# Expert slots transposed in 32x32 blocks by VectorE instead of by TensorE

**Profile.** One profiled execution on the slowest core, in us unless ns is written; L12 is line 12 of the kernel. 1 busy time (PEld: TensorE's weight loads), 2 busy tenths in 40 slices (PEclk: granted clock), 3 DMA queues, 4 the chain that ended last, 5 costly groups with the idle time before them and its releaser, 6 DMA issues.

```text
span 312.6 us, 8198 instructions
## 1 busy us (share of the span) xinstructions
PE 253.1 (81%) x3225; PEld 212.4 (68%) x3225; DVE 170.5 (55%) x434; ACT 81.4 (26%) x179; POOL 154.3 (49%) x171
## 2 busy tenths in 40 slices
PE   0399768995989986967989999999999999998000
PEld 0259334654478776856879989999999999997000
DVE  7993874452335687762364445454544454544094
ACT  4533523221222001100323243242333333341000
POOL 4837527777777777200035446463464635545300
PEclk9999998998699999997899999999999999999655
DMA  5995688969798878586967677786877879761398
GB/s 179 412 374 102 137 172 186 225 161 205 180 218 222 192 198 220 163 276 161 93 172 258 222 247 251 257 254 215 274 239 247 264 231 289 224 200 44 127 380 323
DMA packets 90197, 68.76 MB, mean 220 GB/s; under 512 B 65216, under 2 KB 74944, under 8 KB 90160
## 3 DMA queue, kind: packets, MB, share of 16 engines
q1 hardware_dynamic: 75648, 54.88, 62.6%
q0 software_dynamic: 4320, 9.15, 8.3%
q10 hardware_dynamic: 10192, 4.21, 5.6%
HBM read 43.61 MB, written 24.61 MB: 218 GB/s over the span
## 4 chain that ended last, share of the span: by engine, by line
PE 59%; DMA 13%; DVE 9%; SPq 6%; ACTq 5%; issue 4%; ACT 2%; POOL 1%; POOLq 0%; DVEq 0%
PE ps L989 19%; PE ps L998 19%; PE ps L875 5%; PE ps L860 5%; PE ps L893 4%; ACTq L484 4%; DMA vb<-ybuf 3%; DMA o_heads<-on 3%; DMA stage<-slots 3%; PE ps L849 2%; PE ps L979 2%; DMA qkv<-stage 2%; SPq L286 2%; DMA vb<-qkv 1%; ACT stage L461 1%
## 5 line engine op out<-in xcount | busy, mean ns | idle before, releaser
L441 POOL DMA_INDIRECT ybuf<-ex,dst_of x71 | 68.0, 957 | 96.4 <-DVE ex L815 82.3
L417 POOL DMA_INDIRECT slots<-xrow,slot x64 | 61.6, 963 | 24.7 <-issue 19.2
L989 PE MATMUL ps<-dif,wb 128*128 128x256 f32 (+1 forms) x320 | 70.6, 364 | 1.8 <-DVE xrow L787 1.2
L998 PE MATMUL ps<-wb,xrow 128*128 128x128 f32 x568 | 69.8, 275 | 0.0
L998 PEld LDWEIGHTS ps<-wb,xrow 128*128 128x128 f32 x568 | 66.6, 192 | 0.7
L989 PEld LDWEIGHTS ps<-dif,wb 128*128 128x128 f32 x320 | 54.5, 194 | 8.4 <-issue 2.1
L556 ACT ACTIVATE xrow<-ps,wb 128x256 f32<-128x256 f32 (+1 forms) x80 | 31.7, 447 | 83.6 <-PE ps L989 83.6
L787 DVE TENSOR_SCALAR xrow<-ps,wb 128x256 f32<-128x256 f32 (+1 forms) x80 | 32.6, 450 | 32.1 <-PE ps L989 32.1
L893 PE MATMUL ps<-vb,etz 128*32 128x72 f32 x1024 | 34.2, 302 | 5.4 <-DVE etz L739 2.8
L893 PEld LDWEIGHTS ps<-vb,etz 128*32 128x32 f32 x1024 | 31.8, 127 | 9.7 <-DVE etz L739 6.9
L875 PE MATMUL ps<-qk 64*32 64x128 f32 x1024 | 32.7, 394 | 4.5 <-ACT stage L464 3.1
(11 more groups left out here) (124 smaller groups left out, 196.4 us busy)
## 6 DMA issues: line engine op xcount, KB each, us to landing
wb<-in_wpack SPq DMA_DIRECT2D x40, 578.0 KB, 4.2
slots<-xg SPq DMA_DIRECT2D x1, 4795.0 KB, 20.6
qkv<-stage SPq DMA_DIRECT2D x17, 256.0 KB
qk<-qkv SPq DMA_DIRECT2D x64, 64.0 KB
vb<-ybuf SPq DMA_DIRECT2D x8, 512.0 KB, 6.8
xg<-slots SPq DMA_DIRECT2D x31, 128.0 KB, 4.2
xt<-in_x SPq DMA_DIRECT2D x4, 512.0 KB, 6.8
vb<-qkv ACTq DMA_DIRECT2D x64, 32.0 KB
```

The source lines that it names most:

```text
L417: pool.indirect_dma_start(out=slots, out_offset=bass.IndirectOffsetOnAxis(ap=slot[:, k, t:t + 1], axis=0), in_=xrow[:, t, :], in_offset=No ...
L441: pool.indirect_dma_start(out=ybuf, out_offset=bass.IndirectOffsetOnAxis(ap=dst_of[:, at + n:at + n + 1], axis=0), in_=ys[:, u % RING, n, ...
L989: mm(p_h[j][:, 0:n], wb[:, r, w1_at + j * P:w1_at + (j + 1) * P], xgT[:, r, 0:n], start=True, stop=True).then_inc(h_mm, 1)
L998: last = mm(p_y[u % 2][:, n * DM:(n + 1) * DM], hT[:, r, j, n * P:(n + 1) * P], wb[:, r, w2_at + j * DM:w2_at + (j + 1) * DM], start=(j == ...
```

**Starting point.**

| what | value |
|---|---|
| time, median of 3 runs | 313.78 us (312.04 to 314.29) |
| the profiled execution: its time / its span | 314.31 us / 312.6 us |
| busy share of the span, TensorE / VectorE / ScalarE / GpSimd | 81% / 55% / 26% / 49% |
| TensorE busy, 200 to 280 us | 80.0 of 80 us, granted clock 1.00 |
| VectorE busy, 200 to 280 us | 39.1 of 80 us |
| DMA engines' mean busy share, 200 to 280 us | 0.79 |
| first steady tile to last expert matmul | 158.2 to 286.2 us |
| VectorE transpose of 128x512 elements in the attention part (x16) | 711 ns each |
| TensorE transpose of the slots, line 979, from 170 to 290 us (x60) | 273 ns each |
| ScalarE copy of the transposed slots, line 549 (x40) | 349 ns each |

**Computes.**

```python
def _L0_attn_ref(x, Wq, Wk, Wv, Wfc):
    Q = (x @ Wq.T).reshape(b, s, h, hd)          # h = 16, hd = 8; K and V likewise
    scores = jnp.einsum('bshd,bstd->bsht', Q, K) / math.sqrt(hd)
    attn = jax.nn.softmax(scores, axis=-1)
    out = jnp.einsum('bsht,bstd->bshd', attn, V).reshape(b, s, dm)
    return out @ Wfc.T

def _L0_ffn_ref(x, W1, b1, W2, b2, Wg, bg):      # C = 128, 8 experts, 512 hidden
    gate_scores = jax.nn.softmax(jnp.einsum('btc,ce->bte', x, Wg) + bg, axis=-1)
    h = jax.nn.relu(jnp.einsum('btc,ech->bteh', x, W1) + b1)
    expert_out = jnp.einsum('bteh,ehc->btec', h, W2) + b2
    topk_scores, topk_idx = jax.lax.top_k(gate_scores, TOP_K)   # TOP_K = 2
    top_probs = jax.nn.softmax(topk_scores, axis=-1)
    sel = jnp.take_along_axis(expert_out, topk_idx[..., None], axis=2)
    return jnp.sum(sel * top_probs[..., None], axis=2)

xn = _layernorm(x, axis=-1)                      # x is (4, 1024, 128) float32
x = x + _L0_attn_ref(xn, ...) + _L0_ffn_ref(xn, ...)
```

**Modification.** The rows of a tile are loaded in four DMAs of 32 features each. They land so that partition 32j+p holds, for each group of 32 rows, the features 32j to 32j+31 of its row p; VectorE's transpose, which works within 32x32 blocks, then gives `xgT` directly. TensorE's transposes and ScalarE's copies go away. VectorE transposes tile u+2 between `hidden(u)` and `outputs(u-1)`. The nine tiles of one block move from the first nine rounds of the ring to the last nine, so that tile 39 has one block.

```diff
         def blocks(u):
-            if u % RING == RING - 1 and u // RING < SINGLE_TILES:
-                return PAIR_BLOCKS + u // RING, 1
-            return SH * (u - min(u // RING, SINGLE_TILES)), SH
+            n = u // RING - (NU // RING - SINGLE_TILES)
+            if u % RING == RING - 1 and n >= 0:
+                return PAIR_BLOCKS + n, 1
+            return SH * (u - max(n, 0)), SH
...
+        slots_b = slots.rearrange("(n p) c -> p n c", p=32)
...
             def load_slots(u):
                 r, (at, n) = u % RING, blocks(u)
-                at_least(sp, xg_tr, u - RING + 1)
-                sp.dma_start(xg[:, r, 0:n], slots_v[:, at:at + n, 0:DM]).then_inc(xg_in[r], 16)
+                at_least(sp, xgT_ready, u - RING + 1)
+                for j in range(4):
+                    sp.dma_start(xg[32 * j:32 * j + 32, r, 0:n].rearrange("p n (i c) -> p (n i) c", c=32),
+                                 slots_b[:, 4 * at:4 * (at + n), 32 * j:32 * j + 32]).then_inc(xg_in[r], 16)
...
-            def copy_slots(u):
-                act.wait_ge(xg_tr, u + 1)
-                at_least(act, h_mm, HB * (u - RING + 1))
-                n = blocks(u)[1] * P
-                nc.scalar.copy(xgT[:, u % RING, 0:n], p_x[:, 0:n]).then_inc(xgT_ready, 1)
...
-            copy_slots(0)
             for u in range(NU):
                 hidden(u)
-                if u + 1 < NU:
-                    copy_slots(u + 1)
...
+            def transpose_slots(u):
+                r, n = u % RING, blocks(u)[1] * P
+                dve.wait_ge(xg_in[r], 64 * (u // RING + 1))
+                at_least(dve, h_mm, HB * (u - RING + 1))
+                v.transpose(xgT[:, r, 0:n], xg[:, r, 0:blocks(u)[1]].rearrange("p n c -> p (n c)")).then_inc(xgT_ready, 1)
+
+            dve.wait_ge(ex_ready, 2 * NC)
+            transpose_slots(0)
             add_attention(NC - 3)
             normalise(NC - 1)
+            transpose_slots(1)
...
             hidden(0)
             slot_weights()
+            transpose_slots(2)
             dve.wait_ge(dst_ready, 1)
             add_attention(NC - 2)
             for u in range(1, NU):
                 hidden(u)
+                if u + 2 < NU and u > 0:
+                    transpose_slots(u + 2)
                 outputs(u - 1)
...
-            def transpose_slots(u):
-                r = u % RING
-                pe.wait_ge(xg_in[r], 16 * (u // RING + 1))
-                at_least(pe, xgT_ready, u)
-                for n in range(blocks(u)[1]):
-                    last = nc.tensor.transpose(p_x[:, n * P:(n + 1) * P], xg[:, r, n, 0:DM], ident[:])
-                last.then_inc(xg_tr, 1)
...
-            transpose_slots(0)
             hidden(0)
-            transpose_slots(1)
             project_heads(NC - 2)
             for u in range(1, NU):
                 hidden(u)
-                if u + 1 < NU:
-                    transpose_slots(u + 1)
                 outputs(u - 1)
```

More of the change, by code:

```diff
@@ L147, in build @@
         p_d = bank[6]
-        p_x, p_y = bank[0], [bank[1], bank[7]]
+        p_y = [bank[1], bank[7]]
         even, odd = range(0, HB, 2), range(1, HB, 2)
@@ L213, in build @@
         xg_in = sems("xg_in", RING)
-        xg_tr = sem("xg_tr")
         xgT_ready = sem("xgT_ready")
```

**After the run.** The kernel now needs 2.3% more time.

The changed kernel took 322.63 us (median of 4 runs, 319.15 to 324.61), the kernel before beside it 313.96 us (4 runs, 312.04 to 314.29). The ratio is 1.0227, 95% interval 1.0165 to 1.0289. The change made the kernel slower by about 7 us; the interval leaves open whether by more than 2%. The ratio compares undisturbed executions only (320.89 and 319.15 us of the changed kernel), and so is smaller than the quotient of the medians; the profiled executions of the changed kernel (324.38 us) and of the experiments e1 and e4 (313.37 and 324.47 us) are slower ones, with times by stage that are about 2% too long at most. The profiled span was 322.6 us against 312.6 before.

A forecast was written before the change was run, and what follows sets the result against it. TensorE set the pace before; after the change, the two-tile slot-load loop was to set it. 313.8 + 8 (loop) + 2.6 (head) - 1.0 (end) = 323.4 us, shaded to 321 us, range 306 to 335.

The forecast's parts named there:

- this loop of 6.7 to 7.7 us: Expert stage: bias add, slot issues, landing, transpose and next bias add close over two tiles, 3.35 to 3.85 us a tile.
- The forecast term, 8 us net: Expert stage, 36 tiles: the slot loop costs 2.5 to 20 us more, likeliest 8, with nothing gained from removing transposes.
- The four issues: Slot loads: one issue of 0.43 us becomes four, all on SyncE, so the last piece starts 1.4 us later.
- The gain of 7.5 us: Expert stage: 71 transposes taken off TensorE are worth about 7.5 us, at 0.21 us for two; forecast as not gained.
- 1,024 packets instead of 256: Slot loads: the last piece has more packets, with the DMA engines already 79% busy; no separate time was given.
- Six further issues ahead of the metadata load: Head of the expert stage: two tiles load before the metadata, six more issues of 0.43 us each, 2.6 us lost.
- One scatter less: End of the kernel: a last tile of one block has one scatter less behind it, 1.0 us gained.
- The 2.4 us taken off: Whole forecast: the sum of 323.4 us was shaded to 321, as small pieces may land sooner than 3.5 us.

The follow-up runs named there:

- e1: The changed kernel with a tile's slots loaded by one DMA instead of four, still 1,024 packets of 128 B, other values: 309.55 us, ratio 0.9925 to the kernel before.
- e4: The changed kernel with the expert metadata loaded ahead of the slots of tiles 0 and 1 instead of behind them: 319.7 us, ratio 1.0243 to the kernel before.

**Why the kernel became slower, and where the prediction held.**

The main cause is that each tile's slots come in four DMAs issued one behind the other on SyncE instead of one. With the load put back to one issue, at the same size and number of packets and with VectorE's transposes kept (on other values), the kernel took 309.55 us, a ratio of 0.9925 (0.9870 to 0.9979) to the kernel before, where the whole change had 1.0227: some 3% of the kernel, over 9 us, hangs on the split into four. That run read its pieces from addresses closer together as well; but the kernel before, with its load merely split in four and the same rows read, took 318.15 us, 1.0178 (1.0068 to 1.0288), so that the split costs by itself: there 4.4 us at the head of the expert stage and 1.1 us in its 34 steady tiles.

**Steady stage: right in mechanism and pace, too dear in size.** The prediction was that a bias add releases the slots' issues, that VectorE needs them two tiles on, ahead of another bias add, and that this loop of 6.7 to 7.7 us, not TensorE, would set the pace. The trace showed two such turns of 6.9 and 6.5 us, and 38.5 us of VectorE waiting for slots from 180 to 285 us; with one issue 3.9 us of it were left. Requesting the slots one tile earlier removed VectorE's waits, which shows that the loop is what made them. The forecast term, 8 us net, was 36 tiles at 3.50 us instead of 3.28. The changed kernel took 3.48 us a tile over 34 tiles (118.27 us, from the hidden parts of tile 5 to those of tile 39), so the pace was met; but the kernel before took 3.35 (113.81 us), not 3.28. The 3.28 came from dividing 128 us by 39 tiles, where the stretch holds 38, the third to the fortieth. So the term measured 4.5 us. Of these, 1.8 us were a fall of TensorE's granted clock (0.79 from 244 to 252 us) behind a wait of 1.97 us for weights; a kernel with the same steady stage, which differed only in loading the metadata first, had no such fall and took 116.81 us, 3.0 us more than before.

**A limit that the prediction didn't name: SyncE's queue.** The four issues were counted as a delay inside the loop, not as work of SyncE. From 200 to 280 us SyncE's queue waited for bias adds for 37.3 us before, 5.4 us after the change, and 38.9 us with a single issue. So the queue was nearly full, and in the chain that ended last it stands alone for 13 us on end, four tiles (211.42 to 224.53 us). The weights wait in the same queue, and it was the weights that TensorE idled for (6.2 us from 180 to 285 us).

**The gain of 7.5 us was real in the main and was lost in new waiting.** At the prediction's price, 0.21 us for two transposes, the 60 blocks of the 34 tiles should give 6.3 us. With one issue the same 34 tiles took 109.16 us, 4.7 us less than before, with 128 B packets and all, TensorE still being idle for 1.4 of 80 us. In the changed kernel TensorE, relieved of the transposes, idled for 6.2 of 80 us.

**Packets: a second limit, named but not summed.** The prediction counted 1,024 packets instead of 256 beside DMA engines 79% busy, without a term. With four issues but 512 B packets the DMA share from 200 to 280 us was 0.84 instead of 0.91. VectorE waited as long, but TensorE idled for 3.0 of 80 us instead of 6.2, and the 34 tiles took 112.73 us; the kernel took 316.9 us (1.0192), which can't be told from the changed one. With the slots requested earlier, the share rose to 0.97 and TensorE waited for weights; the kernel took 317.35 us (1.0170), and the 34 tiles 3.7 us less than after the change. SyncE's queue waited for 2.1 of 80 us there, so the full queue may have held it back as well as the full DMA engines. So the packets are not what made VectorE wait, but in the steady stage they had a part of the loss, and only together with the split: with a single issue of small packets the 34 tiles took 109.16 us. The Trainium skill, "DMA: Bandwidth & Descriptors", section "Why small descriptors are slow (HBM only)", ascribes part of such a price to a fixed overhead for each packet; the higher share at fewer GB/s in this trace (0.91 at 235 against 0.84 at 249 with the packet size alone changed) agrees in direction.

**Head: the step that was sized too small.** Six further issues ahead of the metadata load were put at 2.6 us. From the last attention projection to the issue of the metadata took 1.0 us before and 4.0 us after, and tile 2 started 3.3 us later (16.96 against 13.68 us). What the prediction didn't have is what followed TensorE's wait of 4.33 us here: at a granted clock of 0.50, the hidden parts of tile 2 and the outputs of tile 1 took 1.9 and 1.1 us more than at the full clock (3.75 against 1.89 us, 3.07 against 1.95). 3.3 + 3.0 less some 0.6 for the transposes of three tiles (0.21 us each) comes near the 5.5 us that the head lost, from that projection to the hidden parts of tile 5, after the work moved to the end is taken out. With one issue tile 2's hidden parts took 1.97 us, at a granted clock of 1.00, after an idle time of 2.66 us instead of 4.33. Loading the metadata first regained nothing (head 31.40 us against 31.33), as TensorE then waited 9.67 us for its first tile.

**End: right.** One scatter less was put at 1.0 us; after the moved work is taken out, the end was shorter by 0.8 us.

**The sum.** The forecast was 321 us (306 to 335), slower; it came to 322.63 us. That it came so near is in part luck. Two errors met: a steady term too large by 3.5 us and a head term too small by 3 us. The 2.4 us taken off because pieces might land sooner than 3.5 us weren't borne out either: of the ten last pieces that stand on the chain, eight took 3.7 us or more. And 0.85 us were lost ahead of the stage, for which there was no term.

**What stays open.** How the 9 us divide between the train of issues inside the loop, the fill of SyncE's queue and the way four DMAs of 32 partitions are served. With the same four DMAs issued from two queues, SyncE's queue waited for 27.1 of 80 us again, the 34 tiles gained 4.7 us and the head 2.0, but the kernel took 317.18 us, 1.0167 (1.0050 to 1.0284), which can't be told from the changed kernel. The Trainium skill, "DMA: Bandwidth & Descriptors", section "Issuing engines are not separate DMA queues", says that issuing from several engines saves only the issuing time, since the same 16 DMA engines do the work; the partial gain agrees with it.

**What to carry to other kernels.**

Before an operation is moved off the limiting engine, write down the loop that its input then has to fit in: which event releases the load, how many issues stand in series, the landing time, and how many tiles later an in-order engine blocks on it. Then add up what the issuing queue itself has to do in each tile, and compare that with the time of a tile as it will be after the gain. Here a loop of three tiles hid four issues almost fully and one of two tiles didn't. Count issues ahead of every load on the way into a stage too, and price the idle time of TensorE by the clock it gets afterwards, not only by its length.

**What the runs showed of the hardware.**

Time of the DMA engines for each MB on SyncE's queue, 200 to 280 us, is the queue's share x 16 x 80 us / MB. Two rows of the DMA view (queue, kind: packets, MB, share of 16 engines), of the changed kernel and of the one with a single issue:

```profile
q1 hardware_dynamic: 24975, 16.08, 82.1%
```

```profile
q1 hardware_dynamic: 26041, 17.73, 83.9%
```

Together with the same row of the others (before 16.92 MB at 69.2%; four issues of 512 B rows 17.09 MB at 74.5%) this gives, slots and weights together:

| | one DMA a tile | four DMAs a tile |
|---|---|---|
| 512 B packets | 52.4 us/MB | 55.8 us/MB |
| 128 B packets | 60.6 us/MB | 65.3 us/MB |

Small packets cost 8 to 10 us of engine time a MB. The split alone costs 3 to 5 us at equal packet size, and the kernel before with four issues repeats it (16.80 MB at 74.4%: 56.7 us/MB). The same four DMAs of 128 B packets issued from two queues took 61.2 us/MB over both queues (16.98 MB at 81.2%), close to the single DMA. The cause was not tried.

In the expert stage of the changed kernel TensorE's granted clock fell behind the wait of 4.33 us in the head (0.50 from 162 to 168 us) and behind the wait of 1.97 us in the steady stage (0.53 from 247.3 to 250.3 us), but not behind the wait of 1.83 us that ended at 231.38 us. The two falls cost 3.0 and 1.8 us.
